# Three engines instead of one for the input transform of units 2 and 3 of a Winograd convolution

## The diff under test

`FIRST` goes from 2 to 4, and the calls `transform(Unit(2), h)` and `transform(Unit(3), h)` on POOL become the calls of the shared form on three engines. The written-out orders of all five engines ahead of the loop and behind it are made anew; among other things `largest_of_all` on POOL goes ahead of the pairs of unit 0's second half, and the first products on PE go ahead of `transpose_q(Unit(2), 0)`. The loop's steps, the instructions of each call and the data are the same. The core of the diff:

```diff
-    FIRST = 2
+    FIRST = 4
...
# POOL
             difference(0)
-            rows_apart(Unit(0), 0)
             difference(1)
             difference(2)
+            rows_apart(Unit(0), 0)
             pair_34(Unit(0), 0)
             pair_05(Unit(0), 0)
+            low(Unit(0), 0, "05")
             low(Unit(0), 0, "34")
             rows_apart(Unit(0), 1)
-            low(Unit(0), 0, "05")
+            largest_of_all()
             pair_34(Unit(0), 1)
             pair_05(Unit(0), 1)
+            low(Unit(0), 0, "12")
+            rows_apart(Unit(1), 0)
             low(Unit(0), 1, "34")
-            low(Unit(0), 0, "12")
-            largest_of_all()
-            rows_apart(Unit(1), 0)
...
+            low(Unit(1), 1, "34")
             low(Unit(1), 0, "12")
-            low(Unit(1), 0, "05")
-            pair_34(Unit(1), 1)
             pair_05(Unit(1), 1)
-            low(Unit(1), 1, "34")
             low(Unit(1), 1, "12")
             low(Unit(1), 1, "05")
-            transform(Unit(2), 0)
+            rows_apart(Unit(2), 0)
+            pair_34(Unit(2), 0)
+            pair_05(Unit(2), 0)
+            rows_apart(Unit(2), 1)
+            low(Unit(2), 0, "12")
             low(Unit(2), 0, "34")
-            low(Unit(2), 0, "12")
-            low(Unit(2), 0, "05")
-            transform(Unit(2), 1)
+            pair_34(Unit(2), 1)
...
-            transform(Unit(3), 0)
...
# ACT
+            doubles(Unit(2), 0)
             round_y12(Unit(0), 0)
+            thirds(Unit(2), 0)
+            fourfolds(Unit(2), 0)
...
+            thirds(Unit(3), 0)
...
+            doubles(Unit(3), 0)
+            fourfolds(Unit(3), 0)
...
# DVE
             write_w0(Unit(0), 1)
+            inner_rows(Unit(2), 0)
+            difference_34(Unit(0), 1)
+            pair_12(Unit(2), 0)
             cubic(Unit(2), 1)
...
+            inner_rows(Unit(3), 0)
+            cubic(Unit(3), 1)
+            pair_12(Unit(3), 0)
...
# PE
             transpose_q(Unit(1), 1)
-            transpose_q(Unit(2), 0)
-            m1(Unit(0), 0)
-            m1(Unit(0), 1)
             m3(Unit(0), 0)
             m3(Unit(0), 1)
+            m1(Unit(0), 0)
+            m4(Unit(0), 0)
+            m1(Unit(0), 1)
             m2(Unit(0), 0)
-            m4(Unit(0), 0)
+            m4(Unit(0), 1)
+            transpose_q(Unit(2), 0)
...
```

More of the change, by code:

```diff
@@ L385, in _ @@
             store_wx(Unit(21), 1)
+            store_wx(Unit(22), 0)
             store_t(Unit(23), 0)
@@ L556, in _ @@
             low(Unit(0), 1, "34")
-            low(Unit(0), 0, "12")
-            largest_of_all()
-            rows_apart(Unit(1), 0)
-            low(Unit(0), 1, "12")
[L561 to L565, removed]
+            low(Unit(0), 1, "05")
+            pair_34(Unit(1), 0)
+            pair_05(Unit(1), 0)
+            low(Unit(1), 0, "34")
+            rows_apart(Unit(1), 1)
@@ L584, in _ @@
+            pair_34(Unit(3), 0)
+            pair_05(Unit(3), 0)
             low(Unit(3), 0, "34")
+            rows_apart(Unit(3), 1)
             low(Unit(3), 0, "12")
             low(Unit(3), 0, "05")
-            transform(Unit(3), 1)
+            pair_34(Unit(3), 1)
+            pair_05(Unit(3), 1)
             low(Unit(3), 1, "12")
+            low(Unit(3), 1, "05")
             low(Unit(3), 1, "34")
-            low(Unit(3), 1, "05")
             transform(Unit(4), 0)
+            low(Unit(4), 0, "12")
@@ L632, in _ @@
             residual(Unit(23), 1)
-            low(Unit(26), 1, "12")
             low(Unit(26), 1, "05")
             low(Unit(26), 1, "34")
+            low(Unit(26), 1, "12")
             transform(Unit(27), 0)
+            low(Unit(27), 0, "12")
             low(Unit(27), 0, "34")
-            low(Unit(27), 0, "12")
             low(Unit(27), 0, "05")
@@ L643, in _ @@
             low(Unit(27), 1, "05")
+            residual(Unit(24), 1)
             low(Unit(27), 1, "12")
-            residual(Unit(24), 1)
             transform(Unit(28), 0)
+            low(Unit(28), 0, "12")
             low(Unit(28), 0, "34")
-            low(Unit(28), 0, "12")
             low(Unit(28), 0, "05")
@@ L681, in _ @@
             residual(Unit(28), 0)
+            residual(Unit(28), 1)
             low(Unit(31), 1, "05")
+            low(Unit(31), 1, "34")
             low(Unit(31), 1, "12")
-            low(Unit(31), 1, "34")
-            residual(Unit(28), 1)
             residual(Unit(29), 0)
@@ new lines, in _ @@
+            high(Unit(1), 1, "34")
+            high(Unit(1), 0, "12")
+            std_x(Unit(2), 0)
+            weights_high(4)
+            high(Unit(1), 1, "12")
+            copy_m3(Unit(0), 0)
+            weights_high(0)
+            high(Unit(1), 1, "05")
+            weights_high(5)
+            normalise(Unit(2), 0)
+            copy_m1(Unit(0), 0)
+            copy_m3(Unit(0), 1)
+            copy_sum(Unit(0), 0)
+            std_x(Unit(2), 1)
+            copy_m1(Unit(0), 1)
+            square(Unit(2), 0)
@@ new lines, in _ @@
+            high(Unit(2), 1, "05")
+            copy_m3(Unit(1), 0)
+            copy_sum(Unit(1), 0)
+            scale_out(Unit(0), 0)
+            std_x(Unit(3), 1)
+            copy_m1(Unit(1), 1)
+            normalise(Unit(3), 1)
+            copy_sum(Unit(1), 1)
+            scale_out(Unit(0), 1)
+            square(Unit(3), 0)
+            round_y3(Unit(1), 0)
+            copy_m3(Unit(1), 1)
+            round_y0(Unit(1), 0)
+            round_y12(Unit(1), 0)
+            thirds(Unit(3), 0)
@@ new lines, in _ @@
+            std_x(Unit(4), 0)
+            square(Unit(3), 1)
+            doubles(Unit(3), 0)
+            fourfolds(Unit(3), 0)
+            copy_m1(Unit(1), 2)
+            high(Unit(3), 0, "34")
+            copy_m3(Unit(1), 2)
+            high(Unit(3), 0, "05")
+            thirds(Unit(3), 1)
+            high(Unit(3), 0, "12")
+            copy_sum(Unit(1), 2)
+            round_y12(Unit(1), 1)
+            doubles(Unit(3), 1)
+            fourfolds(Unit(3), 1)
+            normalise(Unit(4), 0)
@@ new lines, in _ @@
+            high(Unit(3), 1, "12")
+            round_y0(Unit(1), 1)
+            high(Unit(3), 1, "05")
+            round_y3(Unit(1), 1)
+            round_y0(Unit(1), 2)
+            round_y12(Unit(1), 2)
+            high(Unit(3), 1, "34")
+            round_y3(Unit(1), 2)
+            std_x(Unit(4), 1)
+            std_t(Unit(0), 0, 0)
+            copy_m1(Unit(2), 0)
+            square(Unit(4), 0)
+            normalise(Unit(4), 1)
+            w_normalise(Unit(0), 0, 0)
+            copy_m3(Unit(2), 0)
@@ new lines, in _ @@
+            copy_sum(Unit(2), 0)
+            std_t(Unit(0), 0, 1)
+            std_t(Unit(0), 1, 0)
+            copy_m1(Unit(2), 1)
+            copy_wx(Unit(0), 0, 0)
+            copy_m3(Unit(2), 1)
+            square(Unit(4), 1)
+            w_normalise(Unit(0), 0, 1)
+            copy_sum(Unit(2), 1)
+            high(Unit(4), 0, "12")
+            high(Unit(4), 0, "34")
+            std_x(Unit(5), 0)
+            high(Unit(4), 0, "05")
+            scale_out(Unit(1), 0)
+            w_normalise(Unit(0), 1, 0)
@@ L1011, in _ @@
-            scale_out(Unit(2), 1)
-            high(Unit(5), 1, "34")
-            round_y0(Unit(3), 0)
+            high(Unit(5), 0, "12")
+            copy_m1(Unit(3), 1)
+            copy_wx(Unit(1), 0, 0)
+            normalise(Unit(6), 1)
+            copy_sum(Unit(3), 1)
+            std_t(Unit(1), 1, 1)
+            w_normalise(Unit(1), 0, 1)
+            copy_m3(Unit(3), 1)
+            square(Unit(6), 0)
+            copy_wx(Unit(1), 0, 1)
+            std_x(Unit(7), 0)
+            normalise(Unit(7), 0)
@@ new lines, in _ @@
+            scale_out(Unit(2), 0)
+            std_x(Unit(7), 1)
+            w_normalise(Unit(1), 1, 0)
+            high(Unit(5), 1, "05")
+            high(Unit(5), 1, "34")
+            high(Unit(5), 1, "12")
+            scale_out(Unit(2), 1)
+            square(Unit(6), 1)
+            round_y3(Unit(3), 0)
+            round_y0(Unit(3), 0)
+            normalise(Unit(7), 1)
+            copy_m3(Unit(3), 2)
+            copy_m1(Unit(3), 2)
+            round_y12(Unit(3), 0)
+            square(Unit(7), 0)
@@ new lines, in _ @@
+            square(Unit(28), 1)
+            copy_wx(Unit(23), 1, 0)
+            normalise(Unit(29), 1)
+            high(Unit(28), 0, "12")
+            copy_wx(Unit(23), 1, 1)
+            round_y3(Unit(25), 1)
+            copy_m1(Unit(26), 0)
+            square(Unit(29), 0)
+            high(Unit(28), 0, "34")
+            std_t(Unit(24), 0, 0)
+            w_normalise(Unit(24), 0, 0)
+            copy_m3(Unit(26), 0)
+            round_y0(Unit(25), 2)
+            round_y12(Unit(25), 2)
@@ L1191, in _ @@
             round_y0(Unit(26), 0)
-            high(Unit(28), 1, "12")
+            high(Unit(28), 1, "05")
+            square(Unit(29), 1)
             round_y3(Unit(26), 0)
+            round_y0(Unit(26), 1)
             round_y12(Unit(26), 0)
@@ L1205, in _ @@
```

(208 more changed lines are left out.)

1847 lines of the change are left out of this document (797 added, 1050 removed).

## What the kernel has to compute

```python
x = x + _L0_conv_ref(_ln_c(x), g_pos, g_neg, bias, input_factor, output_factor)
t = _to_tokens(x)
t = t + _L0_ffn_ref(_ln_t(t), W, V, gamma, beta)
x = _from_tokens(t, x)

def _L0_conv_ref(...):          # the 3x3 convolution, three weight sets
    v = dac(x * input_factor)   # clip and round to 8 bits
    v = pad(swapaxes(v, -2, -1), 1)
    patches = unfold2d(v, 3, 3, 1, 1)
    fv = patches + 0.1 * patches ** 3
    g = g_pos - g_neg
    outs = [einsum('bctfyx,ocyx->btfo', fv, g[i]) for i in range(3)]
    mem_out = adc(outs[-1])     # round and clip each set
    for i, bit in enumerate(reversed(range(3))):
        mem_out = mem_out + adc(outs[i]) * 2.0 ** bit
    return transpose(mem_out * output_factor + bias, (0, 3, 2, 1))

def _L0_ffn_ref(...):           # Wx = batch-normalised x @ W.T, then over t:
    yt = sigmoid(wx_t + yt @ V.T)
```

## Where the time went without the edit

| | us |
|---|---|
| median of 3 executions | 1781.86 |
| lowest and highest | 1781.68, 1783.03 |
| the profiled execution's own time | 1785.13 |
| its span in the profile | 1782.9 |
| PE busy | 1617.7 (91% of the span) |
| DVE busy | 1376.6 (77%) |
| POOL busy | 1301.9 (73%) |
| ACT busy | 1261.7 (71%) |

### Its profile

One profiled execution on the slowest core, in us unless ns is written; L12 is line 12 of the kernel. 1 busy time (PEld: TensorE's weight loads), 2 busy tenths in 40 slices (PEclk: granted clock), 3 DMA queues, 4 the chain that ended last, 5 costly groups with the idle time before them and its releaser, 6 DMA issues. The chain is left out here.

```text
span 1782.9 us, 31944 instructions
## 1 busy us (share of the span) xinstructions
PE 1617.7 (91%) x8898; PEld 955.5 (54%) x8898; DVE 1376.6 (77%) x4024; ACT 1261.7 (71%) x2838; POOL 1301.9 (73%) x926
## 2 busy tenths in 40 slices
PE   0089999999999999999999999999999998599974
PEld 0034455555555555555555555555555555488874
DVE  7789988777877787878787878887876565588864
ACT  4466787777777777777777777768675555599874
POOL 5678898887878787878887878787888311058556
PEclk9999999999999999999999999999999999699987
DMA  3012223332222233322222222223222322989998
GB/s 142 24 60 83 92 80 110 99 105 100 95 95 95 97 97 103 98 97 95 96 95 97 95 95 95 95 72 119 72 73 70 97 87 84 374 337 406 430 414 329
DMA packets 94977, 240.65 MB, mean 135 GB/s; under 512 B 5712, under 2 KB 72016, under 8 KB 88400
## 3 DMA queue, kind: packets, MB, share of 16 engines
q1 hardware_dynamic: 94800, 238.57, 37.2%
HBM read 137.89 MB, written 100.66 MB: 134 GB/s over the span
## 5 line engine op out<-in xcount | busy, mean ns | idle before, releaser
L2486 PE MATMUL bank<-arena,Uh 128*128 128x512 f16 x1728 | 548.3, 386 | 9.3 <-DVE bank L1573 4.9
L2486 PE MATMUL bank<-H,Uh 128*128 128x512 f16 x864 | 331.4, 384 | 5.8 <-ACT arena L765 3.3
L2486 PE MATMUL bank<-arena,Ul 128*128 128x512 f16 x864 | 333.1, 386 | 0.0
L2486 PE MATMUL bank<-H,Ul 128*128 128x512 f16 x864 | 331.3, 383 | 0.0
L2486 PE MATMUL bank<-L,Uh 128*128 128x512 f16 x864 | 331.3, 383 | 0.0
L2486 PEld LDWEIGHTS bank<-arena,Uh 128*128 128x128 f16 x1728 | 170.0, 98 | 209.1 <-issue 12.2
L714 ACT ACTIVATE arena<-arena,nm_x,rk_x 128x128 int16<-128x128 f32 x512 | 203.6, 482 | 45.3 <-DVE nm_x L1524 40.5
L3343 PE MATMUL zp<-y_w,vt 128*128 128x128 f32 x1152 | 203.4, 328 | 34.4 <-ACT y_w L3243 16.0
L3226 POOL TENSOR_TENSOR arena<-arena,y_w 128x2048 f32<-128x2048 f32 x32 | 144.9, 4544 | 118.6 <-ACT y_w L3243 113.0
L542 POOL TENSOR_TENSOR arena<-arena 128x1024 f32<-128x1024 f32 x64 | 151.4, 2367 | 98.8 <-ACT arena L804 98.8
L3243 ACT ACTIVATE y_w<-z,shift 128x128 f32<-128x128 f32 x576 | 193.1, 395 | 38.6 <-DVE z L3271 21.2
(11 more groups left out here) (118 smaller groups left out, 3248.5 us busy)
## 6 DMA issues: line engine op xcount, KB each, us to landing
arena<-in_x_tok SPq DMA_DIRECT2D x64, 512.0 KB, 3.3
arena<-in_x SPq DMA_DIRECT2D x64, 512.0 KB, 5.1
t_scratch<-arena SPq DMA_DIRECT2D x64, 512.0 KB, 3.8
wx_scratch<-arena SPq DMA_DIRECT2D x64, 512.0 KB, 3.0
arena<-t_scratch SPq DMA_DIRECT2D x16, 2048.0 KB, 14.8
out<-arena SPq DMA_DIRECT2D x16, 2048.0 KB, 18.8
wx_w<-wx_scratch SPq DMA_DIRECT2D x6, 2048.0 KB, 18.5
arena<-wx_scratch SPq DMA_DIRECT2D x6, 2048.0 KB, 15.2
```

Source lines behind the costliest of these rows:

```text
L2486: ins = nc.tensor.matmul(by_k(bank[u.pair(k)][:, :]), weights[:, c, g, tap, :], data, start=first and n == 0, stop=n == 3 * TAPS - 1, skip ...
```

## On the chip

The edit saved 0.76% of the run time.

The changed kernel took 1768.95 us (median of 4 executions, 1768.54 to 1771.95) against 1781.77 us before on the same chip: ratio 0.9924, 95% interval 0.9911 to 0.9936, so 0.64 to 0.89% faster. The forecast was 1776.5 us with a range from 1769 to 1783: the direction was right, the gain of 12.8 us is more than twice the 5.3 us that were forecast, and the time lies just under the range.

What follows compares the result with a forecast made beforehand. Phase 1 was taken as PE work behind a late start, with 10.8 us of gaps to 200 us. Start 6.5 less 2 us, new orders 1 to 2: about 5.5 us gained, so 1776.5 us, range 1769 to 1783.

Steps and rivals of the forecast that it cites:

- the sum: Whole kernel: 6.5 less 2 us gained at phase 1's start, 1 to 2 more from new orders, about 5.5 us.
- the start: Start of phase 1's products on PE: 6.5 us gained, less 2.
- the new orders: Term added to the gain at the start of phase 1: 1 to 2 us more.
- the 1 to 3 us of gaps: PE in phase 1: DVE's 5 to 9 us more work may add 1 to 3 us of PE gaps.
- The earlier start: Before PE's first products: largest-weight step earlier, 3-and-4 parts near 78 us, all low parts near 83; worth 5 to 8 us.
- The sharing: Units 2 and 3: POOL loses some 25 us; unit 3's parts follow the earlier start, keeping the gain, not adding one.
- The amounts of moved work: Units 2 and 3: POOL loses some 25 us of work, DVE takes about 5 to 9 us more.
- The later gaps: PE's gaps in later phase 1, after 200 us: only about 4 us more, beyond 10.8 us from 87 to 200.

## Afterwards

### Why the prediction had the direction right and the size wrong

**The main cause of what was measured is two gains that add up within their intervals, and the prediction saw one.** With the new orders ahead of the loop alone the kernel took 1773.75 us (0.9944 of the kernel before), with the new orders behind the loop alone 1778.26 us (0.9965), with both 1768.95 us (0.9924). In the profiles the 12.7 us are 6.3 us of an earlier end of the convolution, 5.5 us of a shorter way from there to phase 2, and 1.0 us in phase 2.

**The step that failed is the sum: it ended with phase 1's start and put the border to phase 2 at nothing, without a reason.** The forecast of about 5.5 us was built from the first 200 us, and took the rest of the kernel as unchanged. But the change also made the orders of the last units anew, and no wait or DMA between 1,490 and 1,545 us had been read. There PE stood idle for 15.7 us ahead of phase 2, and phase 2 now begins 39.6 us behind the last product instead of 45.1. The reason is the DMA queue: four early loads of 1,920 KB each share it with phase 1's last stores, and phase 2 starts when the last store has landed. The new orders behind the loop finish unit 30's copies first, so the first two loads are issued at 1499.6 instead of 1514.4 us and are through sooner, and the other two at 1512.4 instead of 1522.8 us. Putting the first two loads 12 us later, with no other engine touched, moved phase 2's start from 1529.1 to 1535.6 us and cost 0.4%, or 7 us (1777.32 us). The Trainium skill, "DMA: Bandwidth & Descriptors", section "Queues, rings and completion order", says that each DMA engine takes the descriptors of one ring in their order. The trace agrees: a 512 KB store issued behind 7.7 MB of loads was followed by phase 2's first DMA 18.7 us later, and 8.3 us later where the first two had been issued 20 us ahead of the store.

**For the convolution the forecast was near by luck.** It gave 4.5 us to the start and 1 to 2 us to "the new orders", for which it read no row, and left out of the sum the 1 to 3 us of gaps that it had itself put on DVE. The convolution ends 6.3 us earlier, but by other steps: the start gained 8.0 us, the lead grew to 16.1 us at 220 us, and 9.5 us of it were lost again by 246 us.

**The earlier start: right in time, in part by the mechanism given.** The prediction said that the largest-weight step would come earlier, that POOL would have the 3-and-4 parts near 78 us and all parts near 83, and that the products would begin with the 3-and-4 parts, a gain of 5 to 8 us. The first product came at 79.3 instead of 87.3 us. It was not that POOL was done sooner: it had all parts of unit 1 at 88.5 us, 2.4 us later than before. The prediction also took all of them to be needed by the first products, at 86.1 us before; the first product needs the 1-and-2 parts alone, which were there at 83.8 us, and stood behind unit 2's transpose, which waited for DVE to 86.5 us. The gain is that PE begins with the pair that is ready first, and that this transpose is out of the way. With PE's old order of the first products in the changed kernel the start went back to 85.3 us and the time rose by 0.5%, to 1778.74 us. That is 8.9 us by the ratios, where 3 to 7 had been expected; in the profile it is 6.1 us of a later start and 3.2 us of a wait for a copy of ACT. The other 2 us of the earlier start were not tried alone.

**The sharing: it was said to keep the gain and to add none of its own. That held, at a weight that it did not give.** With units 2 and 3 back on POOL and everything else as changed, the kernel took 1787.75 us, 18 us above the changed kernel and 0.25% above the one before. PE's first product of unit 2 then starts at 178.0 us, where it starts at 160.9 in the changed kernel and at 175.7 in the one before. 6.9 us of that are PE's wait for POOL there; 5.6 us fall earlier, where ACT stands for 11.4 us in calls that wait for POOL and PE waits for ACT. A part of the price is thus one of orders that do not fit the work. The same shows the other way round: put by hand into the old orders, sharing alone made the kernel slower (1787.02 us, ratio 1.0022), as DVE's added calls stood ahead of one that PE needed, a wait of 6.4 us where it was 1.2. So the gain ahead of the loop belongs to neither part; it needs the earlier start, the lighter POOL and orders on ACT and DVE that fit it. That no row of before showed PE waiting for POOL was true, and of little use: POOL had unit 3's 1-and-2 parts at 174.6 us and PE used them at 175.7 us, a limit that has no wait to show. The amounts of moved work were estimated well: over the whole kernel POOL's busy time fell by 29.5 us (25 was said) and DVE's rose by 6.7 us (5 to 9).

**The later gaps.** The prediction put 1 to 3 us of new PE gaps on DVE's added work, and said that phase 1 from 200 us on had only about 4 us of gaps; it had 7.1 us. The gaps moved: PE's idle time fell from 10.8 us to 5.2 from the first product to 200 us, and rose from 0.5 to 6.4 us from 200 to 300 us, with calls of DVE and of ACT both among what ended them. The sum to 1,380 us is 17.1 us after 17.9. The lead of 14.8 us at unit 2's first product is cut to 6.3 us at the last product, nearly all of it between 220 and 246 us, by idle time and by about 3 us of work at a granted clock of 0.52 to 0.80. The same loss, 9.1 to 9.5 us, is in the traces of the kernel with the new orders ahead of the loop alone, of the one with units 2 and 3 back on POOL and of the one with the old order of first products; it is missing where sharing was put into the old orders. So it comes with the new orders ahead of the loop, and is as large as three quarters of the whole gain. Which engine's lateness causes it was not separated by a run.

### What to carry to other kernels

Where a change makes orders anew in two places, read the rows of both: a stretch of 50 us at the other end held nearly half of this gain. At a border between phases look at the DMA queue first: bulk loads that are put into it shortly ahead of the last store put off the start of the next phase, and issuing them earlier is worth microseconds. An engine that delivers just in time shows no wait; before relying on an earlier start, compare when each input of the next stage is ready with when it would be wanted, and expect work that is moved to another engine to pay only if that engine's order moves with it. A gap between two phases is measured from the same piece of work in both kernels: if the work ahead of it runs late, the gap looks shorter and nothing is gained.

### What the runs showed of the hardware

Phase 2 is the same program in every run here, and yet its length in the eight profiles lies between 237.3 and 242.1 us. The granted clock of its first 60 us goes with it in most: 0.97 in the two profiles with 237.3 and 238.1 us, 0.93 in the one with 239.8 us, 0.90 or 0.91 in those with 242.1, 241.1, 241.1 and 240.5 us, though one at 0.91 took 238.7. The two levels are 1.2 and 2.4 GHz, and PE had been idle for 10 to 20 us just before phase 2. So a difference of 2 or 3 us between single profiles says little here about a kernel; the repeated timings were needed. In the profiles the new orders ahead of the loop alone have phase 2 begin 5.9 us earlier and last 4.8 us less, 10.7 us together, beside a timed 9.6 us. That the 4.8 us belong to the kernel and not to the one execution is not shown.

The clock also moved what looked like a gap. From 1504 to 1520 us the changed kernel's profile has a granted clock of 0.50, and groups of eight small products there took 2.05 us, where they took 1.13 us at 1.00 in the profile of the kernel with the new orders behind the loop alone. PE had waited twice for 2.3 us just before in both profiles, so the orders there do not tell the two apart.

A 512 KB store of `wx` lands after 3.0 us in the median of the whole kernel before. Issued behind the early loads, the last one landed after 11.2 us with the new orders behind the loop alone, and with all four loads issued 5 us ahead of it the queue waited 17.7 us for it.
